# A sequential scan over seven channel states, six steps of 32 columns with one rotation matrix, in place of three doubling steps with three

## The chip, the cores and the metric

The kernel runs on all 8 cores of one Trainium2 chip. Each core takes 16 of the 128 channels; nothing is exchanged between cores. The metric is the device time of the slowest core in microseconds (us).

## The reference, cut to what matters

The input x has shape (32, 128, 2048): batch, channel, time. A diagonal state-space convolution with 64 complex modes per channel runs along time; its result is masked by a length per batch row, and goes through a quantized feed-forward layer over the 2048 time points as features; the input is added at the end.

```python
K = 2.0 * jnp.einsum('hn,hnl->hl', Ct, jnp.exp(dtA[:, :, None] * arange(L))).real
y = irfft(rfft(u, n=2 * L) * rfft(K, n=2 * L)[None], n=2 * L)[..., :L] + u * D[:, None]
y = y * (arange(L)[None, :] < length[:, None])[:, None, :]
...
gate_out = _quant_gemm(qg, sg, w_gate, s_wgate)   # 2048 -> 1024
up_out = _quant_gemm(qu, su, w_up, s_wup)         # 2048 -> 1024
inter = clip(silu(gate_out) * up_out, -10, 10).astype(bfloat16)
out = x + _quant_gemm(qi, si, w_down, s_wdown)    # 1024 -> 2048
```

## The kernel before, in words

A core's 16 channels go in `GROUPS` = 4 groups of 4 channels (`CPG`), so a group has 4 x 32 = 128 rows (channel, batch), numbered g = 0 to 3 (m or i where the feed-forward part is meant). Time is cut into 8 super-blocks of 256 points.

**Convolution.** Within a super-block it is a product with a Toeplitz table (`within`, `tab_t`, L1427 and L1430). What earlier super-blocks give comes through the modes' states at the 7 borders (`STATES`), 64 complex modes = 128 partitions, one column for each border and batch row: `states` (L1391) writes into PSUM (`s_ps`, or `mm_ps` for group 1) what each super-block alone adds to its border, 224 columns a channel. Then the scan adds to each border what comes from the borders before it, and `from_states` (L1440) turns the finished states into outputs.

**The scan.** States are used as a high and a low f16 part (`xst`): `high_states` on ACT (L699) rounds the PSUM value, `low_states` on DVE (L1081) takes the rest. Before the change the scan has 3 doubling steps (`double(g, n)`, L1404): step n adds to borders 2^n and later what stands 2^n borders before, rotated by lambda^(256*2^n). A step is 12 matmuls (4 channels x 3 products of high and low parts) of 192, 160 and 96 columns. The finished borders are rounded in 4 pieces (`SPLITS`: 6, 4, 2 and 3 borders of 4 x 32 columns = 768, 512, 256 and 384 elements). Each step needs matrices of its own, made by `rotation(g, j)`: two instructions of 512 elements, on POOL (L590) or DVE (L1136).

**Feed-forward part.** `turn_y` and `turn_q` transpose, `scaled`, `largest`, `scale` and `rounded_gate` (DVE) and `rounded_up` (POOL, L604) quantize, `gate_up(m, n)` (L1498) multiplies: n = 0, 1 with `w_gate` (`wg`), n = 2, 3 with `w_up` (`wu`), 16 matmuls of 512 columns each. `gate` (L1177), `up` (L1183), `inner` (L1193 to L1197), `largest_inner` follow on DVE, then `down(m, n)` (L1530) with `w_down` (`wd`).

**What sets the order.** Each engine's program is written out by hand. Every engine runs its list in order, and semaphores tie them. Four places matter below:

- The weights are loaded from POOL's list. `load_w(1, k)` (`w_up`, four DMAs, L450) stands behind the four `low_part(1, c)` (L476) of group 1, and each of those needs `high_part(1, c)` (L666) on ACT. The loads of `w_down` (L453) come later in the same list. SP's list has x, the tables and the scale rows (`sw_g` and others).
- `gate_up(0, 2)` is the first that needs `w_up`, `down(0, 0)` the first that needs `w_down`. `w_down`'s room holds group 1's tables before, so its load waits for group 1's convolution.
- `within(i, 1)` reuses the PSUM bank that `up(i - 2, 1)` empties: it waits for `u_scaled` (L1418).
- `make_d(3)` on POOL (three instructions of 1024 elements, L570 and L574) writes into `tab_b` and into the room of group 0's rotation matrices (`lam0`), so it waits for group 2's last scan step.

```python
def high_states(g, n):
    a, b = SPLITS[n]
    ...
        act.wait_ge(step_done[g % 2], STEPS * (g // 2) + n)
```

Of the kernel before, what the change touches and what calls it, by code (L numbers as in the profile page):

```python
# [1656 lines left out]
```

## Time and profile before

| | us |
|---|---|
| median of 3 runs (lowest to highest) | 229.36 (228.22 to 230.33) |
| span of the profiled execution (core 1, the slowest) | 229.2 |
| spans of the 8 cores | 224.0 to 229.2 |
| PE busy | 167.0 (73%) |
| DVE busy | 177.1 (77%) |
| ACT busy | 90.4 (39%) |
| POOL busy | 106.7 (47%) |

The span runs from the first to the last instruction of a core. The time of the profiled execution is not given beside its span; the timed runs' median lies 0.2 us above the span, so 229.2 stands for both. Busy shares are means over stages with different limits: the first 30 us prepare powers and exponentials on DVE and POOL, then come the convolution of groups 0 and 1, then a stage in which the feed-forward part of one group runs beside the convolution of a later one, and a tail of feed-forward work alone.

### The profile page before, as it was taken

Reading aid. Unit: us, or ns where it says so; the run is one execution under the profiler, and the core shown is the slowest. Engines: PE = TensorE matmul, PEld = TensorE weight load, DVE = VectorE, ACT = ScalarE, POOL = GpSimd, SP = SyncE. Lnnn points to the kernel's source line nnn. Section 1 sums busy time; section 2 is a strip of 40 time slices with the busy share of each in tenths; the row PEclk is TensorE's granted clock in tenths of the full one; section 3 lists DMA queues with packets and bytes.
Section 4 is the critical chain, followed back from the end, with each engine's and each line's share of the span. In section 5 each row is a group of like instructions: output and inputs, shape, how many; then the busy total and the mean of one; then the engine's idle time right before and its main releaser. Section 6 shows DMA issues by size and latency. Waiting matters only on the chain.

```text
span 229.2 us, 3145 instructions; the slowest of 8 cores (224.0 to 229.2 us)
## 1 busy us (share of the span) xinstructions
PE 167.0 (73%) x1162; PEld 99.8 (44%) x1162; DVE 177.1 (77%) x318; ACT 90.4 (39%) x127; POOL 106.7 (47%) x122
## 2 busy tenths in 40 slices
PE   0000691865569999905958849999999999999992
PEld 0000151653257796502526615556585454544441
DVE  5999999999986999980499168792858997928843
ACT  2153102681104897840252931538182037450300
POOL 7659769999800699702380090744000003000292
PEclk9999996799558999985797988999999999999998
DMA  4999999937999999999999963454000238500054
GB/s 89 184 189 183 236 234 142 200 53 126 183 211 212 140 192 229 155 185 147 201 193 180 166 175 127 78 147 144 0 3 0 92 84 165 213 3 0 0 204 162
DMA packets 17200, 32.24 MB, mean 141 GB/s; under 512 B 1698, under 2 KB 6050, under 8 KB 16546
## 3 DMA queue, kind: packets, MB, share of 16 engines
q0 software_dynamic: 5312, 12.58, 37.7%
q1 hardware_dynamic: 11874, 19.47, 30.8%
q8 instruction: 9, 0.15, 0.3%
q14 instruction: 5, 0.04, 0.1%
HBM read 40.41 MB, written 4.22 MB: 195 GB/s over the span
## 4 chain that ended last, share of the span: by engine, by line
PE 40%; DVE 28%; issue 8%; ACT 7%; DMA 7%; POOL 5%; another core or an unknown queue 4%; DVEq 0%; ACTq 0%; POOLq 0%
PE mm_ps L1498 9%; PE y_ps L1498 9%; DMA qT<-x_conv 5%; PE y_ps L1440 4%; PE y_ps L1427 3%; DVE wd L1136 3%; POOL u L476 3%; PE s_ps L1530 3%; ACT qT L725 2%; DVE lam L1136 2%; PE s_ps L1404 2%; DVE amax L1155 2%; DVE xs L867 2%; ACT y L707 2%
## 5 line engine op out<-in xcount | busy, mean ns | idle before, releaser
L1498 PE MATMUL y_ps<-wu,qT 128*128 128x512 bf16 x128 | 31.5, 406 | 8.6 <-DMA wu<-w_up 8.6
L1498 PE MATMUL mm_ps<-wg,qT 128*128 128x512 bf16 x128 | 28.6, 379 | 0.0
L604 POOL TENSOR_SCALAR xs<-xs,rs 128x2048 f32<-128x2048 f32 x4 | 7.9, 1977 | 41.8 <-DVE rs L1164 41.8
L476 POOL TENSOR_TENSOR u<-x_stage,u 128x512 f16<-128x512 f32 x8 | 9.9, 1248 | 33.2 <-ACT u L666 33.1
L1148 DVE TENSOR_TENSOR xs<-tp_ps,inv_gu 128x1024 f32<-128x1024 bf16 x16 | 18.6, 1217 | 8.3 <-PE tp_ps L1457 8.3
L1537 PE MATMUL y_ps<-u,ident 128*128 128x512 f16 x18 | 7.1, 568 | 23.6 <-POOL xs L531 23.6
L1498 PEld LDWEIGHTS y_ps<-wu,qT 128*128 128x128 bf16 x128 | 12.9, 104 | 24.6 <-DMA wu<-w_up 8.8
L590 POOL TENSOR_TENSOR lam<-i,lam 128x512 f16<-128x512 f16 x16 | 19.8, 1263 | 0.0
L1183 DVE SCALAR_TENSOR_TENSOR xs<-y_ps,sc,sw_u 128x512 f32<-128x512 f32 x8 | 6.0, 748 | 17.7 <-PE y_ps L1498 17.7
L707 ACT ACTIVATE y<-y_ps 128x512 bf16<-128x512 f32 x16 | 9.5, 596 | 24.9 <-PE y_ps L1440 24.9
L1498 PEld LDWEIGHTS mm_ps<-wg,qT 128*128 128x128 bf16 x128 | 12.4, 98 | 13.9
L1155 DVE TENSOR_REDUCE amax<-xs 128x1 f32<-128x2048 f32 x8 | 18.2, 2278 | 0.1
L725 ACT ACTIVATE qT<-tp_ps 128x1024 bf16<-128x1024 bf16 x12 | 11.6, 1020 | 13.0 <-PE tp_ps L1480 13.0
L1530 PE MATMUL mm_ps<-wd,tab_t 128*128 128x512 bf16 (+1 forms) x56 | 13.7, 400 | 3.6 <-DMA wd<-w_down 3.6
L657 POOL TENSOR_TENSOR inv_gu<-xo,inv_gu 128x512 f32<-128x512 f32 x4 | 5.0, 1276 | 24.3 <-DVE xo L1233 24.3
L1427 PE MATMUL y_ps<-u,tab_t 128*128 128x512 f16 x36 | 11.4, 431 | 5.7 <-DVE xs L1183 3.4
L1537 PEld LDWEIGHTS y_ps<-u,ident 128*128 128x128 f16 x18 | 2.2, 131 | 27.2 <-issue 26.9
L720 ACT ACTIVATE q_gate<-xs 128x1024 bf16<-128x1024 f32 x8 | 8.0, 1048 | 12.2 <-DVE xs L1169 12.2
L699 ACT ACTIVATE xst<-s_ps,sign 128x768 f16<-128x768 f32 (+3 forms) x12 | 7.9, 656 | 11.3 <-PE s_ps L1404 6.7
L1404 PE MATMUL s_ps<-xst,lam 128*128 128x192 f16 (+2 forms) x108 | 8.9, 236 | 4.4 <-DVE xst L1081 4.3
L1530 PE MATMUL y_ps<-wd,tab_t 128*128 128x512 bf16 x48 | 11.0, 379 | 0.0
L1081 DVE SCALAR_TENSOR_TENSOR xst<-s_ps,sign,xst 128x768 f16<-128x768 f32 (+3 forms) x12 | 8.5, 708 | 3.1 <-ACT xst L699 3.1
(245 smaller groups left out, 402.9 us busy)
## 6 DMA issues: line engine op xcount, KB each, us to landing
wg<-w_gate POOLq DMA_DIRECT2D x4, 1024.0 KB, 29.2
wu<-w_up POOLq DMA_DIRECT2D x4, 1024.0 KB, 40.2
wd<-w_down POOLq DMA_DIRECT2D x4, 1024.0 KB, 36.8
x_stage<-x_conv SPq DMA_DIRECT2D x10, 256.0 KB, 10.1
inv_gu<-x_tok SPq DMA_DIRECT2D x2, 1024.0 KB, 10.1
out<-inv_gu SPq DMA_DIRECT2D x7, 256.0 KB, 2.4
qT<-x_conv SPq DMA_DIRECT2D x6, 256.0 KB, 11.2
tab_t<-kpad SPq DMA_DIRECT2D x3, 512.0 KB, 7.1
```

Source lines behind the costliest of these rows:

```text
L476: pool.tensor_tensor(out=u_of[g][:, c, 1, :], in0=x_slots[slot_of(n)], in1=u_of[g][:, c, 0, :], op=ALU.subtract).then_inc(u_lo, 1)
L590: pool.tensor_tensor(out=lam_of[g][:, j % 2, v, :, :, :].rearrange("p c f n -> p (c f) n"), in0=i64[:, :].unsqueeze(1).to_broadcast([P, 2 ...
L707: act.activation(y[:, :, c, :], y_ps[:, c % 2, :].rearrange("p (i b) -> p i b", b=B), ACT.Copy, scale=1.0 / KSCALE).then_inc(y_ready, 1)
L725: act.activation(qT[:, n // 2, 8 * (n % 2):8 * (n % 2) + 8, :].rearrange("p k t -> p (k t)"), qT_ps[i][n], ACT.Copy).then_inc(qT_sb, 1)
L1136: dve.tensor_tensor(out=lam_of[g][:, j % 2, v, :, :, :].rearrange("p c f n -> p (c f) n"), in0=i64[:, :].unsqueeze(1).to_broadcast([P, 2 * ...
L1148: last = dve.tensor_tensor(out=xs[:, g, part], in0=tp_ps[:, half, :], in1=inv_gu[:, g, part], op=ALU.mult)
L1155: dve.tensor_reduce(amax[:, g:g + 1], xs[:, g, :], axis=AX.X, op=ALU.max, apply_absolute_value=True).then_inc(amax_ready, 1)
L1404: last = pe.matmul(s_of[g][:, c, B * d:SCOLS], lam_of[g][:, n % 2, w, c, :, :].rearrange("p f n -> p (f n)"), xst_of[g][:, v, c, 0:SCOLS - ...
L1427: pe.matmul(y_ps[:, s, :], tab_t_g[:, c, w, 0:P], u[:, c, v, :], start=(w == 0 and v == 0), stop=False, skip_group_check=True)
L1498: last = pe.matmul(gu_ps[n], qT[:, g, k, :], w[:, k, 512 * half:512 * half + 512], start=(k == 0), stop=(k == NB - 1))
L1530: last = pe.matmul(dn_ps[m][n][:, 0:width], qiT_of[m % 2][:, k, :], wd[:, k, first:first + width], start=(k == 0), stop=(k == KIN - 1))
L1537: pe.matmul(y_ps[:, 1, :], ident16[:, :], u0[:, 0, 0, :], start=True, stop=True, skip_group_check=True)
```

## The change

The scan becomes sequential. Step n (0 to 5) takes border n, once finished, rotates it by lambda^256 and adds it to border n + 1: 12 matmuls of 32 columns. One rotation matrix a group serves all six steps. Each of the 7 borders is rounded by itself (128 elements each on ACT and on DVE). `STEPS` is 6, `NPOW` 9 in place of 11.

```diff
 def double(g, n):
-    pe.wait_ge(lam_ready[g % 2], 2 * (STEPS * (g // 2) + n + 1))
-    pe.wait_ge(x_lo[g % 2], 4 * (g // 2) + n + 1)
-    d = 2 ** n
+    pe.wait_ge(lam_ready[g % 2], 2 * (g // 2) + 2)
+    pe.wait_ge(x_lo[g % 2], STATES * (g // 2) + n + 1)
     for c in range(CPG):
         for w, v in PARTS:
-            last = pe.matmul(s_of[g][:, c, B * d:SCOLS],
-                             lam_of[g][:, n % 2, w, c, :, :].rearrange("p f n -> p (f n)"),
-                             xst_of[g][:, v, c, 0:SCOLS - B * d], ...)
+            last = pe.matmul(s_of[g][:, c, B * n + B:B * n + 2 * B],
+                             lam_of[g][:, w, c, :, :].rearrange("p f n -> p (f n)"),
+                             xst_of[g][:, v, c, B * n:B * n + B], ...)
 def high_states(g, n), low_states(g, n):
-    a, b = SPLITS[n]
+    a, b = n, n + 1
```

Rotations: POOL makes 3 (groups 0, 2, 3; 6 instructions) where it made 8 (16 instructions), DVE 1 (2 instructions) where it made 4 (8 instructions). `make_d(3)` gets a room of its own (`d_last`) and no longer waits for group 2's scan:

```diff
+d_last = sb("d_last", [P, 2 * CPG * SUPER], F16)
 make_d(g):
     pool.wait_ge(s_done, CPG * g)
-    pool.wait_ge(step_done[(g - 1) % 2], STEPS * ((g - 1) // 2 + 1))
```

The steps of groups 2 and 3 are spread over the feed-forward products; `gate_up` takes a step into its middle:

```diff
+    if step is not None and k == NB // 2 - 1:
+        double(m + 2, step)
...
-    gate_up(0, 0)
-    double(2, 0)
+    gate_up(0, 0, 0)
     turn_q(0, 1)
-    gate_up(0, 1)
-    double(2, 1)
-    gate_up(0, 2)
+    gate_up(0, 1, 1)
     double(2, 2)
+    gate_up(0, 2, 3)
+    double(2, 4)
     turn_q(1, 0)
-    gate_up(0, 3)
+    gate_up(0, 3, 5)
```

In the loop (groups 1 and 3) the four calls are `gate_up(i - 1, n, (0, 1, 3, 5)[n])`, with `double(i + 1, 2)` and `double(i + 1, 4)` behind n = 1 and n = 2.

ACT's list at the start of group 1, before. `wd<-qT` are `high_part(1, 2)` and `high_part(1, 3)`, `tab_b<-y_ps` is `turned_b(1)`, `xst<-s_ps` are pieces of group 0's states:

```order
L699 ACTIVATE xst<-s_ps,sign 128x4x192 [waits s_done]
L682 ACTIVATE wd<-wd 128x4x256 [waits d1_ready,d_ready]
L666 ACTIVATE wd<-qT 128x512 [waits x_in2]
L666 ACTIVATE wd<-qT 128x512 [waits x_in3]
L699 ACTIVATE xst<-s_ps,sign 128x4x128 [waits step_done0]
L688 ACTIVATE tab_b<-y_ps 128x1024 [waits bT_done] x2
```

The same place after:

```order
L686 ACTIVATE xst<-s_ps,sign 128x4x32 [waits s_done]
L669 ACTIVATE wd<-wd 128x4x256 [waits d1_ready,d_ready]
L686 ACTIVATE xst<-s_ps,sign 128x4x32 [waits step_done0]
L653 ACTIVATE wd<-qT 128x512 [waits x_in2]
L686 ACTIVATE xst<-s_ps,sign 128x4x32 [waits step_done0]
L675 ACTIVATE tab_b<-y_ps 128x1024 [waits bT_done] x2
L686 ACTIVATE xst<-s_ps,sign 128x4x32 [waits step_done0]
L653 ACTIVATE wd<-qT 128x512 [waits x_in3]
```

`high_part(1, 3)` stood behind no scan step; now it stands behind `turned_b(1)` and three rounded borders that wait for scan steps.

DVE's list around `gate_up(0, 2)`, before: the piece of group 2's states, then `largest(1, 1)`, `scale(1, 1)`, `up(0, 0)` (L1183), `inner(0, 0)`:

```order
L1177 SCALAR_TENSOR_TENSOR xs<-mm_ps,sc,sw_g 128x512 [waits gu_done]
L1081 SCALAR_TENSOR_TENSOR xst<-s_ps,sign,xst 128x4x64 [waits x_hi0]
L1155 TENSOR_REDUCE amax<-xs 128x1 [waits xs_ready]
L1161 TENSOR_SCALAR sc<-amax 128x1 [waits amax_ready]
L1164 RECIPROCAL rs<-sc 128x1 [waits sc_ready]
L1183 SCALAR_TENSOR_TENSOR xs<-y_ps,sc,sw_u 128x512 [waits gu_done]
```

And after:

```order
L1171 SCALAR_TENSOR_TENSOR xs<-mm_ps,sc,sw_g 128x512 [waits gu_done]
L1081 SCALAR_TENSOR_TENSOR xst<-s_ps,sign,xst 128x4x32 [waits x_hi0]
L1149 TENSOR_REDUCE amax<-xs 128x1 [waits xs_ready]
L1155 TENSOR_SCALAR sc<-amax 128x1 [waits amax_ready]
L1158 RECIPROCAL rs<-sc 128x1 [waits sc_ready]
L1081 SCALAR_TENSOR_TENSOR xst<-s_ps,sign,xst 128x4x32 [waits x_hi0]
L1177 SCALAR_TENSOR_TENSOR xs<-y_ps,sc,sw_u 128x512 [waits gu_done]
```

The first L1081 row is now border 4 of group 2, which needs `double(2, 3)` in the middle of `gate_up(0, 2)`; the second is border 5, which needs `double(2, 4)` behind it. Before, the one L1081 row needed only `double(2, 1)`, ahead of `gate_up(0, 2)`.

PE's list at that place, after (`tp_ps<-ident,q_gate` is `turn_q(1, 0)`; L1501 is `gate_up`, L1407 a scan step):

```order
L1407 MATMUL s_ps<-xst,lam 128x32 x12
L1501 MATMUL y_ps<-wu,qT 128x512 x8
L1407 MATMUL s_ps<-xst,lam 128x32 x12
L1501 MATMUL y_ps<-wu,qT 128x512 x8
L1407 MATMUL s_ps<-xst,lam 128x32 x12
L1483 MATMUL tp_ps<-ident,q_gate 128x128 x16
```

The two groups of 16 matmuls with `wu` and the one scan step between them have become halves with four scan steps around and inside them.

## Rows read from the trace of the kernel before

**Rows 1.** The page, part 2: DMA engines' busy tenths in 40 slices of 5.73 us.

```profile
DMA  4999999937999999999999963454000238500054
```

**Rows 2.** The chain of waits, core 1, 97 to 165 us: start, length, what.

```profile
97.06 8.55 another core or an unknown queue
105.65 6.53 PE y_ps L1498 x16
...
150.81 0.99 PE s_ps L1404 x12
...
155.25 0.83 PE s_ps L1404 x12
...
160.43 0.51 PE s_ps L1404 x12
```

**Rows 3.** Timeline of PE, core 1: start, busy, what, idle before and releaser.

```profile
121.42 1.14 PE L1427 MATMUL y_ps<-u,tab_t 128*128 128x512 f16 x3 [3.42 <-DVE xs L1183]
...
134.72 5.31 PE L1530 MATMUL mm_ps<-wd,tab_t 128*128 128x512 bf16 x16 [3.60 <-DMA wd<-w_down]
```

**Rows 4.** Timeline of PE on core 4.

```profile
107.69 5.32 PE L1498 MATMUL y_ps<-wu,qT 128*128 128x512 bf16 x16 [10.66 <-DMA wu<-w_up]
...
133.23 2.97 PE L1530 MATMUL mm_ps<-wd,tab_t 128*128 128x512 bf16 x13
```

**Rows 5.** Spans and granted clock of the cores, core 4.

```profile
core 4: 226.8 us, clock 0.911
```

**Rows 6.** Timeline of POOL, core 1.

```profile
39.82 6.62 POOL L590 TENSOR_TENSOR lam<-i,lam 128x512 f16<-128x512 f16 x4
46.40 3.25 POOL L476 TENSOR_TENSOR wd<-x_stage,wd 128x512 f16<-128x512 f32 x2
49.61 2.72 POOL L476 TENSOR_TENSOR wd<-qT,wd 128x512 f16<-128x512 f32 x2
52.28 3.03 POOL L450 DMA_DIRECT2D wu<-w_up  x4
...
112.83 1.91 POOL L570 TENSOR_TENSOR tab_b<-z_all,es 128x1024 f32<-128x1024 f32 x1 [8.29 <-PE s_ps L1404]
...
117.13 2.41 POOL L574 TENSOR_TENSOR tab_b<-tab_b,lam 128x1024 f32<-128x1024 f32 x1
```

**Rows 7.** Timeline of ACT, core 1.

```profile
48.06 0.63 ACT L666 ACTIVATE wd<-qT 128x512 f16<-128x512 f32 x1 [0.86 <-DMA qT<-x_conv]
...
49.35 1.94 ACT L688 ACTIVATE tab_b<-y_ps 128x1024 f16<-128x1024 f16 x2
...
113.16 1.94 ACT L725 ACTIVATE qT<-tp_ps 128x1024 bf16<-128x1024 bf16 x2 [13.00 <-PE tp_ps L1480]
```

**Rows 8.** Windows of core 1; the last two numbers are DMA share and GB/s.

```profile
48.00:52.00 4.00, 3.22 (x44) 2.85 (x42) 3.45 (x6) 3.56 (x5) 4.00 (x3) 1.00 0.41 52
52.00:56.00 4.00, 1.75 (x18) 1.38 (x16) 4.00 (x3) 0.90 (x1) 4.00 (x6) 1.00 0.76 118
```

**Rows 9.** Instruction groups with shapes apart, core 1: busy us, mean ns.

```profile
L1081 DVE SCALAR_TENSOR_TENSOR xst<-s_ps,sign,xst 128x768 f16<-128x768 f32 x3 | 3.0, 1007 | 1.5 <-ACT xst L699 1.5
...
L1081 DVE SCALAR_TENSOR_TENSOR xst<-s_ps,sign,xst 128x256 f16<-128x256 f32 x3 | 1.4, 477 | 1.1 <-ACT xst L699 1.1
...
L699 ACT ACTIVATE xst<-s_ps,sign 128x256 f16<-128x256 f32 x3 | 1.4, 462 | 0.0
```

**Rows 10.** Timeline of DVE, core 1.

```profile
8.58 0.33 DVE L915 SCALAR_TENSOR_TENSOR xs<-xs 128x176 f32<-128x176 f32 x1
...
113.06 2.23 DVE L1193 TENSOR_TENSOR xs<-xs 128x512 f32<-128x512 f32 x1
...
120.01 0.60 DVE L1081 SCALAR_TENSOR_TENSOR xst<-s_ps,sign,xst 128x384 f16<-128x384 f32 x1
120.54 0.73 DVE L1183 SCALAR_TENSOR_TENSOR xs<-y_ps,sc,sw_u 128x512 f32<-128x512 f32 x1
...
160.47 0.75 DVE L1183 SCALAR_TENSOR_TENSOR xs<-y_ps,sc,sw_u 128x512 f32<-128x512 f32 x1 [2.88 <-PE y_ps L1498]
161.32 0.69 DVE L1193 TENSOR_TENSOR xs<-xs 128x512 f32<-128x512 f32 x1
...
163.12 0.61 DVE L1081 SCALAR_TENSOR_TENSOR xst<-s_ps,sign,xst 128x384 f16<-128x384 f32 x1
```

More of the change, by code:

```diff
@@ L40 @@
 KROW = PAD + SUPER
-NPOW = 11
+NPOW = 9
 LOG_C, NC_E = 5, 32
@@ L148, in program @@
         tab_c_of = [tab_c1 if g == 1 else tab_c0[:, :, :, :] for g in range(GROUPS)]
-        lam_of = [lam1 if g == 1 else lam0[:, :, :, :, :, :] for g in range(GROUPS)]
+        lam_of = [lam1 if g == 1 else lam0[:, :, :, :, :] for g in range(GROUPS)]
         xst_of = [xst1 if g == 1 else xst0[:, :, :, :] for g in range(GROUPS)]
@@ L628, in _ @@
             low_part(2, 3)
-            rotation(2, 0)
+            rotation(2)
             pool.wait_ge(conv_done, 2 * CPG)
@@ L757, in _ @@
             act.wait_ge(zis_ready, 1)
-            lams = slice(NPOW - STEPS, NPOW)
             top, low = slice(0, HALF), slice(HALF, P)
             for rows, f, src, factor in ((top, 0, zr, 1.0), (low, 0, zi, 1.0), (top, 1, zi, 1.0), (low, 1, zr, -1.0)):
-                last = act.activation(lam16[rows, 0, :, :, f], src[rows, lams, :], ACT.Copy, scale=factor)
+                last = act.activation(lam16[rows, 0, :, f], src[rows, NPOW - 1, :], ACT.Copy, scale=factor)
             last.then_inc(lam16_hi, 1)
@@ L1254, in _ @@
             mask(0, 0)
+            low_states(0, 3)
+            low_states(0, 4)
             low_states(1, 0)
-            low_states(0, 3)
+            low_states(0, 5)
+            low_states(1, 1)
+            low_states(0, 6)
             mask(0, 1)
-            rotation(1, 2)
-            low_states(1, 1)
+            low_states(1, 2)
+            low_states(1, 3)
             mask(1, 0)
-            low_states(1, 2)
+            low_states(1, 4)
             mask(1, 1)
-            low_states(1, 3)
+            low_states(1, 5)
+            low_states(1, 6)
             scaled(0, 0)
@@ L1317, in _ @@
                 gate(i - 1, 0)
+                if more:
+                    low_states(i + 1, 2)
                 gate(i - 1, 1)
                 if more:
-                    low_states(i + 1, 2)
+                    low_states(i + 1, 3)
+                    low_states(i + 1, 4)
                 up(i - 1, 0)
@@ L1482, in turn_q, with gate_up @@
                     last.then_inc(qT_done, 1)
-            def gate_up(m, n):
+            def gate_up(m, n, step=None):
                 g, half = n // 2, n % 2
@@ L1601, in _ @@
                 for n in range(4):
-                    gate_up(i - 1, n)
-                    if more and n < STEPS:
-                        double(i + 1, n)
+                    gate_up(i - 1, n, (0, 1, 3, 5)[n] if more else None)
+                    if more and n in (1, 2):
+                        double(i + 1, 2 * n)
                     if n == 1:
```

131 lines of the change are left out of this document (69 added, 62 removed).

## The prediction, made before the changed kernel ran

> **What bounds the kernel now.** I read the chain of waits first. Its longest step that is no work lies at 97.06 us: PE stands for 8.55 us until `w_up` has landed and starts `gate_up(0, 2)` at 105.65 [rows 2]. The timeline of PE shows two more stops behind it: 3.42 us at 121.42, where `within(2, 1)` waits for `up(0, 1)` on DVE, and 3.60 us at 134.72, where `down(0, 0)` waits for `w_down` [rows 3]. The DMA slices explain the two weight waits: the engines are nearly full from 57 to 126 us, after a dip from 46 to 57 us [rows 1], in which POOL has not yet issued `w_up` (first issue 52.28, rows 6). So up to 134.7 us two arrivals govern core 1: call them T = 105.65 (`w_up`) and W = 134.72 (`w_down`). Whatever makes the front shorter only lengthens the wait for T. Core 4 is different: T is 107.69 there, and `down(0, 0)` starts at 133.23 without a wait, so its end follows T by 25.5 us of work [rows 4]; its span is 226.8 [rows 5]. From 147 to 165 us PE runs without a stop, and the scan steps of group 3 (0.99, 0.83 and 0.51 us) stand on the path [rows 2].
>
> **The change, part by part.** The sum is made against the span of 229.2, which lies 0.2 under the median shown, and I add the 0.2 at the end.
>
> *Preparation.* Two powers fewer take 32 of 176 elements from some 24 DVE instructions in a row like L915 [rows 10]. The slope of L1081 is (1007 - 477) / 512 = 1.04 ns an element [rows 9], so 33 ns each, 0.8 us. The gain moves everything to about 50 us forward.
>
> *When `w_up` is issued.* Before, POOL made 4 rotation instructions from 39.82 for 6.62 us (1.65 each), then the four `low_part(1, c)`; it was never free, and the issue came at 52.28 [rows 6]. After, two of the rotations are gone, 3.3 us. But ACT holds `high_part(1, 3)` (at 48.06 before, rows 7) behind `turned_b(1)` and borders 1 to 3. `turned_b(1)` started at 49.35 and took 1.94 [rows 7]; it needs `low_c(1)` and `turn_b(1)` as before. With 0.8 saved in front, and one more border rounded ahead of it, it ends near 50.8. Border 3 takes ACT 0.35 (462 ns at 256 elements less the slope), `high_part(1, 3)` 0.6, `low_part(1, 3)` 1.2 to 1.4 (2.72 / 2, rows 6): issue at about 53.0, 0.7 us later than before. Bounds: 50.0 if the borders cost nothing (2.3 earlier), 55 if each border's round trip through PE, ACT and DVE (about 2 us) is exposed. The lost time falls where the DMA share is 0.41 to 0.76 [rows 8], and the table and x loads on SP's queue go out slightly earlier. I take +0.5 us for T and for W; bounds -2.3 and +2.5. The x loads of group 3 and the residual rows now reach the queue before W too and can take part of its tail; that is inside the upper bound.
>
> *The rest of the front.* Six rotation instructions less on DVE and shorter steps bring PE to `gate_up(0, 2)` some 5 us earlier, I estimate. Cover: the wait for T, 8.55 us before [rows 2]. Worth nothing. If group 2's scan were late there, this cover would still hold 10 us.
>
> *Behind T.* This is a new wait. DVE's list has border 4 of group 2 ahead of `largest(1, 1)`, and border 4 needs `double(2, 3)`, which PE reaches only in the middle of `gate_up(0, 2)`. At the low clock (6.53 us for 16, rows 2) that is T + 3.3, with the step T + 4. Then ACT 0.4, DVE 0.4, `largest` and `scale` 2.6: T + 7.4. Only then can POOL do `rounded_up(1)` (2 us) and start `make_d(3)` at T + 9.4; so the room of its own that the change gives `make_d(3)` does not let it run during the wait for `w_up`. Border 5 waits on ACT behind `turn_q(1, 0)`'s copies, which ended at 115.10 = T + 9.45 [rows 7]; with two scan steps more on PE, T + 10.7 with the border's ACT part, T + 11.1 with DVE's. So `up(0, 0)`, which ran at T + 6.55, starts at T + 11.1. `inner(0, 0)` begins at T + 12 and again meets `make_d(3)` (T + 9.4 to T + 15.6), though only its last two instructions. Before, it took 113.06 to 120.01, 6.95 us, beside all three [rows 6, 10]; alone it takes 161.32 to 163.12, 1.8 us [rows 10]. I take 4.7. Border 6 adds 0.35, `up(0, 1)` 0.75: done at T + 17.9, where it was 121.27 = T + 15.6. So everything behind `within(2, 1)` is 2.3 us later, counted from T. On core 1 this is still covered: PE was ready for `down(0, 0)` at 131.1 (134.72 - 3.60, rows 3), now at 133.9, and W is 135.2. On core 4 nothing covers it: 226.8 + 0.5 + 2.3.
>
> *Group 3's scan, 147 to 165 us.* PE pays 6 x 12 matmuls of 32 columns. The 96-column step costs 0.51, 42.5 ns a matmul [rows 2]; streaming alone (0.99 - 0.51 over 12 x 96 columns = 0.42 ns a column) would be 13 ns. I take 34 ns, nearer the row: 0.41 a step, 2.45 in all against 0.99 + 0.83 + 0.51 = 2.33: +0.1; bounds -1.4 and +0.7 (even +1.5 if a step with so few columns ran at 53 ns). The Trainium skill ("TensorE: Matmul & The Clock Gate", section "Wait — 56ns, not 53.3ns?") puts a floor of about 25 ns under the start-to-start time, which it also gives for 32 columns. By that figure the six steps would be 1.8 us and this term -0.5 instead of +0.1; no row before has a bf16 or f16 matmul this short.
> The waits: borders 1 to 4 come in time, since half a `gate_up` (1.7 us) lies between steps. Border 5 does not. It stands in DVE's list behind `up(1, 0)` and `inner(1, 0)`, which start when `gate_up(1, 2)` ends (E): 160.47 to 163.12 before, so it is done at E + 3.05. PE reaches `double(3, 5)` at E + 0.4 + 1.7 = E + 2.1. It stands 1.0 us. No weight wait follows, so on every core this comes through: +1.1 with the term above.
>
> *Sum.* Core 1: 229.2 + 0.5 + 1.1 = 230.8. Core 4: 226.8 + 0.5 + 2.3 + 1.1 = 230.7. The slowest core: 230.8, and 0.2 more for the median: 231.0, 0.7% over 229.36. A measurement of this kernel can tell about 1% from no change, so this is within it.
>
> **Rivals.**
> *A, `w_up` goes out earlier.* The borders on ACT cost little and x of group 1 is there at 48 us, so the removed rotations count: issue 2.3 us earlier, T and W 2.3 earlier. For it: the DMA engines have room at 48 to 56 us [rows 8]. Against: three scan round trips stand ahead of `high_part(1, 3)`. Time: 229.4 - 2.3 + 1.1 = 228.2. If border 5 is in time as well and the steps are as cheap as their columns (-1.4): 229.4 - 2.3 - 0.5 = 226.6, faster.
> *B, the DVE chain behind T decides on all cores.* If `inner(0, 0)` meets the whole of `make_d(3)` again (6.95 us, not 4.7), `up(0, 1)` ends at T + 20.1, 4.5 later than before. Core 1 starts `down(0, 0)` at 131.1 + 0.5 + 4.5 = 136.1, core 4 ends at 226.8 + 0.5 + 4.5 + 1.1 = 232.9: with 0.2, 233.1. It decides as soon as PE is ready after W. For it: the cover on core 1 is only 1.3 us in my sum, none on core 4. Against: `make_d(3)` has a start of 2.6 us on `inner`.
> *C, short matmuls are dear.* At 53 ns the six steps cost 3.8 us, 1.5 more than before: 229.4 + 0.5 + 1.0 + 1.5 = 232.4.
>
> **How the numbers follow.** My forecast, 0.42; its own range 229.6 to 232.2. A at 228.2, 0.15; A with all hidden, 226.6, 0.10. B 0.22, C 0.07; something I don't see, 0.04. Faster by over 1% (below 227.1) takes A's last case and a little: 0.12. Slower by over 1% (above 231.7): B, C and the upper fifth of the forecast, 0.38. Within: 0.50. The range leaves out the fastest case and what lies beyond B: 227.8 to 233.5.
>
> **What would show it.** In the profile of after: `wu`'s first issue near 53 us, PE's wait for `w_up` grown from 8.6 to some 14 us and T near 106; L1183's first row near T + 11 with L1193 to L1197 still stretched by POOL's L569 and L573; the PE wait in front of `within(2, 1)` still there (3 to 4 us); on the core that was last a short wait for `w_down` left; a wait of about 1 us on PE in the middle of the last `gate_up(1, 3)`; short steps of 0.4 us. Wrong: an issue of `wu` before 51 us, `make_d(3)` done before T, no stop in `gate_up(1, 3)`, or a step over 0.55 us.

## The result, and the profile after

The changed kernel took 233.35 us (median of 4 runs, 232.89 to 234.35) against 229.85 us for the one before (228.22 to 231.0, 4 runs): a ratio of 1.0178 with a 95% interval of 1.0132 to 1.0225. The same file, run again later, gave 1.0163 [1.0107, 1.0219]. The forecast of 231.0 us, within 1% of no change, was wrong; the time lies in the range given with it. A measured time is 1.7 to 2.4 us above the span of the slowest core wherever both are on record, so the execution of before whose rows were read (span 229.2) was itself a long one, near 231.2; a median of 229.4 belongs to a span near 227.4.

The cores of after, their spans and granted clocks:

```profile
core 0: 226.9 us, clock 0.942
core 1: 223.8 us, clock 0.937
...
core 4: 224.0 us, clock 0.920
...
core 7: 231.2 us, clock 0.934
```

The spread is the first thing to see: 7.4 us between the fastest and the slowest core, where before had 5.2 (224.0 to 229.2). In some executions of any of these kernels the cores of one die run longer at a lower granted clock; the ratios and averages leave them out, and the profiled execution of `behind`, below, is one of them. Over the others the two kernels compare so (the repeat of after, 6 executions, beside 15 of before on the same chip): the slowest core 231.4 against 227.7, the mean of the eight 227.9 against 225.2. So of the 3.7 us on the slowest core 2.7 are in the mean of the cores, and 1.0 is a wider scatter.

POOL on core 7, the slowest (columns as in rows 6), with `w_up`'s issue and `make_d(3)`:

```profile
48.35 1.16 POOL L476 TENSOR_TENSOR wd<-qT,wd 128x512 f16<-128x512 f32 x1 [1.44 <-ACT wd L653]
52.75 1.15 POOL L476 TENSOR_TENSOR wd<-qT,wd 128x512 f16<-128x512 f32 x1 [3.24 <-ACT wd L653]
53.84 3.03 POOL L450 DMA_DIRECT2D wu<-w_up  x4
...
116.01 1.96 POOL L596 TENSOR_SCALAR xs<-xs,rs 128x2048 f32<-128x2048 f32 x1 [29.40 <-DVE rs L1158]
117.95 1.90 POOL L569 TENSOR_TENSOR tab_b<-z_all,es 128x1024 f32<-128x1024 f32 x1
119.83 2.35 POOL L569 TENSOR_TENSOR d_last<-z_all,es 128x1024 f32<-128x1024 f32 x1
122.25 2.40 POOL L573 TENSOR_TENSOR tab_b<-tab_b,d_last 128x1024 f32<-128x1024 f32 x1
```

POOL now stands idle twice for ACT's halves of `x` (1.44 and 3.24 us), which [rows 6] didn't have, and `w_up` goes out at 53.84, on the eight cores from 52.4 to 54.6 (before 51.8 to 53.7). PE on the same core:

```profile
108.89 3.36 PE L1501 MATMUL y_ps<-wu,qT 128*128 128x512 bf16 x8 [15.97 <-DMA wu<-w_up]
112.08 0.45 PE L1407 MATMUL s_ps<-xst,lam 128*128 128x32 f16 x12
112.38 1.89 PE L1501 MATMUL y_ps<-wu,qT 128*128 128x512 bf16 x8
...
117.78 0.45 PE L1407 MATMUL s_ps<-xst,lam 128*128 128x32 f16 x12 [0.59 <-DVE xst L1081]
...
126.27 1.44 PE L1430 MATMUL y_ps<-u,tab_t 128*128 128x512 f16 x3 [5.32 <-DVE xs L1177]
...
135.43 3.62 PE L1536 MATMUL mm_ps<-wd,tab_t 128*128 128x512 bf16 x16
...
145.66 1.89 PE L1501 MATMUL mm_ps<-wg,qT 128*128 128x512 bf16 x8
148.82 0.45 PE L1407 MATMUL s_ps<-xst,lam 128*128 128x32 f16 x12 [1.27 <-DVE xst L1081]
...
153.04 0.45 PE L1407 MATMUL s_ps<-xst,lam 128*128 128x32 f16 x12 [0.30 <-DVE xst L1081]
...
163.36 0.45 PE L1407 MATMUL s_ps<-xst,lam 128*128 128x32 f16 x12 [1.16 <-DVE xst L1081]
...
165.39 0.81 PE L1430 MATMUL y_ps<-u,tab_t 128*128 128x512 f16 x3
```

Read beside [rows 2 to 4]. T is 108.89 here and lies between 100.0 and 108.9 on the eight cores (before 102.3 to 108.1). `within(2, 1)` starts at T + 17.4 (before T + 14.2 to 15.8). `down(0, 0)` starts at T + 26.5 without a wait, and on no core of after does it wait for `w_down`, where before six of the eight waited 1.4 to 5.1 us. From `gate_up(1, 0)` to `within(3, 0)` there are 19.7 us (165.39 - 145.66) with three stops; before it was 16.8 to 17.0 on the six cores that had waited for `w_down` and 17.4 to 17.6 on the two others. From `within(3, 0)` to PE's last matmul it is 60.4 us in both kernels.

The loads of `w_down` go out sooner than before. POOL on core 1 of before, and on core 7 of after:

```profile
86.15 1.49 POOL L453 DMA_DIRECT2D wd<-w_down  x2
...
91.60 1.49 POOL L453 DMA_DIRECT2D wd<-w_down  x2
```

```profile
81.11 1.49 POOL L453 DMA_DIRECT2D wd<-w_down  x2
...
85.14 1.47 POOL L453 DMA_DIRECT2D wd<-w_down  x2
```

On the eight cores it is 80.1 to 81.3 and 84.2 to 85.3, and before it was 84.9 to 87.1 and 90.4 to 92.6: the convolution of group 1, which frees the room, ends sooner, and a rotation less stands between the two pairs of loads.

DVE on core 7, behind T:

```profile
112.97 0.35 DVE L1081 SCALAR_TENSOR_TENSOR xst<-s_ps,sign,xst 128x128 f16<-128x128 f32 x1 [17.39 <-ACT xst L686]
113.24 2.27 DVE L1149 TENSOR_REDUCE amax<-xs 128x1 f32<-128x2048 f32 x1
...
117.28 0.35 DVE L1081 SCALAR_TENSOR_TENSOR xst<-s_ps,sign,xst 128x128 f16<-128x128 f32 x1 [1.38 <-ACT xst L686]
117.55 0.74 DVE L1177 SCALAR_TENSOR_TENSOR xs<-y_ps,sc,sw_u 128x512 f32<-128x512 f32 x1
118.40 2.01 DVE L1187 TENSOR_TENSOR xs<-xs 128x512 f32<-128x512 f32 x1
120.44 2.02 DVE L1189 TENSOR_SCALAR xs<-xs 128x512 bf16<-128x512 f32 x1
122.49 2.71 DVE L1191 TENSOR_TENSOR xs<-xs,inv_i 128x512 f32<-128x512 bf16 x1
125.12 0.34 DVE L1081 SCALAR_TENSOR_TENSOR xst<-s_ps,sign,xst 128x128 f16<-128x128 f32 x1
125.39 0.73 DVE L1177 SCALAR_TENSOR_TENSOR xs<-y_ps,sc,sw_u 128x512 f32<-128x512 f32 x1
```

The first row is border 4: DVE was idle for 17.39 us and could have done `largest(1, 1)` in it, but the border stands first and needs T. So `rounded_up(1)` and `make_d(3)` start only at T + 7.1 and T + 9.1, and `inner(0, 0)` (118.40 to 125.20) meets nearly the whole of `make_d(3)`: 6.8 us where it takes 1.8 alone [rows 10]. The kernel before has the same meeting (6.95 us).

### The profile page after: what moved, and what is told of

It is laid out like the page before. It is cut to its first block, busy times and chain, and to the rows that moved or that the text cites. A ratio compares the mean times of both kernels' runs of the same rounds, so it can differ in the third digit from the quotient of the medians.

```text
span 231.2 us, 3448 instructions; the slowest of 8 cores (223.8 to 231.2 us)
## 1 busy us (share of the span) xinstructions
PE 158.9 (69%) x1306; PEld 95.3 (41%) x1306; DVE 164.0 (71%) x322; ACT 89.5 (39%) x139; POOL 94.6 (41%) x112
## 4 chain that ended last, share of the span: by engine, by line
DVE 37%; PE 31%; ACT 9%; issue 8%; another core or an unknown queue 7%; DMA 5%; SPq 1%; DVEq 0%
PE y_ps L1501 7%; PE mm_ps L1501 6%; DVE xs L1142 6%; DVE amax L1149 6%; DMA qT<-x_conv 5%; ACT qT L712 3%; PE s_ps L1536 3%; DVE wd L1069 2%; PE y_ps L1430 2%; PE s_ps L1407 2%; ACT y L694 2%; DVE xst L1081 2%; PE mm_ps L1395 2%; PE y_ps L1536 1%
## 5 line engine op out<-in xcount | busy, mean ns | idle before, releaser
L1501 PE MATMUL y_ps<-wu,qT 128*128 128x512 bf16 x128 | 30.7, 392 | 16.0 <-DMA wu<-w_up 16.0
L596 POOL TENSOR_SCALAR xs<-xs,rs 128x2048 f32<-128x2048 f32 x4 | 7.9, 1973 | 71.1 <-DVE rs L1158 71.1
L1501 PE MATMUL mm_ps<-wg,qT 128*128 128x512 bf16 x128 | 29.1, 379 | 0.0
L1081 DVE SCALAR_TENSOR_TENSOR xst<-s_ps,sign,xst 128x128 f16<-128x128 f32 x21 | 7.2, 345 | 30.0 <-ACT xst L686 29.9
L1501 PEld LDWEIGHTS y_ps<-wu,qT 128*128 128x128 bf16 x128 | 12.2, 100 | 29.8 <-DMA wu<-w_up 16.1
L686 ACT ACTIVATE xst<-s_ps,sign 128x128 f16<-128x128 f32 x21 | 7.7, 365 | 30.3 <-PE s_ps L1407 26.3
L1501 PEld LDWEIGHTS mm_ps<-wg,qT 128*128 128x128 bf16 x128 | 12.1, 98 | 13.2
L694 ACT ACTIVATE y<-y_ps 128x512 bf16<-128x512 f32 x16 | 9.5, 597 | 18.0 <-PE y_ps L1443 17.9
L1407 PE MATMUL s_ps<-xst,lam 128*128 128x32 f16 x216 | 8.2, 177 | 9.7 <-DVE xst L1081 9.7
L1430 PE MATMUL y_ps<-u,tab_t 128*128 128x512 f16 x36 | 10.3, 398 | 5.3 <-DVE xs L1177 5.3
L1407 PEld LDWEIGHTS s_ps<-xst,lam 128*128 128x128 f16 x216 | 7.4, 96 | 14.3 <-issue 11.3
L1536 PE MATMUL mm_ps<-wd,tab_t 128*128 128x512 bf16 (+1 forms) x56 | 12.1, 364 | 0.0
L1177 DVE SCALAR_TENSOR_TENSOR xs<-y_ps,sc,sw_u 128x512 f32<-128x512 f32 x8 | 6.0, 746 | 6.2 <-PE y_ps L1501 6.2
## 6 DMA issues: line engine op xcount, KB each, us to landing
inv_gu<-x_tok SPq DMA_DIRECT2D x2, 1024.0 KB, 10.7
```

The lines of the kernel that those rows point to most:

```text
L694: act.activation(y[:, :, c, :], y_ps[:, c % 2, :].rearrange("p (i b) -> p i b", b=B), ACT.Copy, scale=1.0 / KSCALE).then_inc(y_ready, 1)
L1081: dve.scalar_tensor_tensor(out=xst_of[g][:, 1, :, B * a:B * b], in0=s_of[g][:, :, B * a:B * b], scalar=sign[:, 0:1], in1=xst_of[g][:, 0, : ...
L1407: last = pe.matmul(s_of[g][:, c, B * n + B:B * n + 2 * B], lam_of[g][:, w, c, :, :].rearrange("p f n -> p (f n)"), xst_of[g][:, v, c, B * ...
L1430: pe.matmul(y_ps[:, s, :], tab_t_g[:, c, w, 0:P], u[:, c, v, :], start=(w == 0 and v == 0), stop=False, skip_group_check=True)
L1501: last = pe.matmul(gu_ps[n], qT[:, g, k, :], w[:, k, 512 * half:512 * half + 512], start=(k == 0), stop=(k == NB - 1))
L1536: last = pe.matmul(dn_ps[m][n][:, 0:width], qiT_of[m % 2][:, k, :], wd[:, k, first:first + width], start=(k == 0), stop=(k == KIN - 1))
```

## The experiments

All of them only reorder instructions. They ran on three chips, on which before itself took 229.4 to 232.0 us, so each ratio is against before on the same chip; a time read from two profiles can differ by 1 to 2 us for that reason alone. "Slowest" and "mean" are the span of the slowest core and the mean span, each minus before's. Stretch is `gate_up(1, 0)` to `within(3, 0)`, in the profiled execution, as are the columns in between (range of the eight cores; where the stretch has one figure, some cores show up to 0.3 less).

| run | ratio [95%] | slowest, mean | within(2,1) - T | wait for w_down | stretch |
|---|---|---|---|---|---|
| after_again | 1.0163 [1.0107, 1.0219] | +3.7, +2.7 | 17.3 to 17.7 | none | 19.7 |
| issue | 0.9991 [0.9948, 1.0034] | -0.5, +0.2 | 17.5 to 17.7 | 0 to 3.5 | 17.6 to 19.7 |
| behind | 1.0133 [1.0046, 1.0219] | +3.1, +2.2 | 11.9 to 12.7 | 4.7 to 8.9 | 17.8 |
| pool_only | 1.0030 [0.9976, 1.0083] | +1.1, +0.3 | 13.0 to 13.8 | 1.9 to 4.0 | 17.8 |
| dve_only | 1.0084 [1.0044, 1.0125] | +2.0, +1.0 | 12.0 to 12.7 | 3.9 to 7.1 | 17.8 |
| scan3 | 1.0009 [0.9963, 1.0055] | +0.4, -0.1 | 17.5 to 17.7 | 0 to 0.3 | 16.7 |
| all3 | 1.0009 [0.9967, 1.0052] | +0.1, +0.5 | 12.1 to 17.2 | 4.0 to 10.7 | 16.7 |
| issue_pool_scan3 | 1.0012 [0.9968, 1.0056] | 0.0, 0.0 | 12.8 to 13.8 | 4.9 to 9.7 | 16.7 |
| before_early | 1.0071 [1.0032, 1.0110] | +1.7, +2.7 | 13.9 | none | 17.6 |
| early | 1.0136 [1.0092, 1.0179] | +3.1, +4.0 | 14.2 | none | 19.7 |
| early_pool | 0.9971 [0.9940, 1.0002] | -0.9, +0.3 | 11.9 | none | 19.7 |
| early_behind | 1.0018 [0.9986, 1.0049] | +0.4, +1.4 | 12.8 to 13.5 | none | 19.7 |
| early_scan3 | 1.0005 [0.9978, 1.0032] | 0.0, +0.9 | 14.2 | none | 16.7 |
| early_all3 | 0.9867 [0.9822, 0.9912] | -3.1, -2.1 | 12.8 to 13.5 | none | 16.7 |
| early_pool_scan3 | 0.9816 [0.9769, 0.9864] | -4.1, -3.2 | 11.9 | none | 16.7 |
| mid_all3 | 0.9939 [0.9912, 0.9966] | -1.2, -0.8 | 12.8 | none | 16.7 |

### Three suspects, one at a time, in the changed kernel

**issue**: ACT rounds `x`'s last row block ahead of border 2's step.

```diff
             high_part(1, 2)
+            high_part(1, 3)
             high_states(0, 2)
             turned_b(1)
             high_states(0, 3)
-            high_part(1, 3)
```

> The changed kernel, with high_part(1, 3) on ACT ahead of high_states(0, 2), turned_b(1) and high_states(0, 3), and nothing else. It takes the scan borders from in front of the issue of w_up. Theory 1 (w_up is issued late because of the borders on ACT, and the time follows T): first issue of wu near 50.5 us in place of 53.8, T 1 to 3 us earlier on the median of the cores, ratio to before 1.005 to 1.013 in place of 1.018. Rival (T is set by the total of bytes in the DMA engines, not by when w_up starts): issue earlier, T and the ratio within 0.3% of before the edit.

`w_up` went out at 49.7 to 51.0 instead of 52.4 to 54.6, T was 101.7 to 105.5, and the ratio fell from 1.0163 to 0.9991 (intervals that don't touch), further than the theory said. The spread of the spans shrank from 7.8 to 4.0 us: of the 4.2 us on the slowest core 2.6 are in the mean. `down(0, 0)` started at 132.0 to 133.9, and five of the eight cores waited for `w_down` again. This run shows within itself what the wait is good for: on the five cores that waited the stretch is 17.6 to 17.8 us, on the three that did not it is 19.7.

**scan3**: in group 3's scan, steps 0 and 5 are moved behind whole `gate_up` calls, and DVE's and ACT's parts of borders 1, 2 and 6 change places with `largest`, `gate`, `silu` and `up(1, 1)`.

```diff
-                    gate_up(i - 1, n, (0, 1, 3, 5)[n] if more else None)
-                    if more and n in (1, 2):
-                        double(i + 1, 2 * n)
+                    gate_up(i - 1, n, (None, 1, 3, None)[n] if more else None)
+                    if more:
+                        double(i + 1, (0, 2, 4, 5)[n])
```

> The changed kernel, with the steps of group 3 (147 to 165 us) laid out so that DVE and ACT are in time: step 0 behind gate_up(1, 0) in place of its middle, step 5 behind gate_up(1, 3) in place of its middle, border 1 on DVE ahead of largest(2, 1), border 2 ahead of gate(1, 0), up(1, 1) ahead of border 6, border 2 on ACT ahead of both silu. Theory 1 (group 3's scan costs 2.7 us of waits on PE, 1.27 + 0.30 + 1.16, and all of it comes through): the stretch from the first matmul of gate_up(1, 0) to within(3, 0) goes from 19.7 to 17 us, ratio to before 1.006 to 1.010 in place of 1.018. Rival (DVE is the bound there, PE's waits only show it, and the time is lost again in the DVE work of 170 to 190 us): PE's waits go, ratio above 1.014.

PE's rows for the six steps on core 7 of this run:

```profile
145.63 0.46 PE L1407 MATMUL s_ps<-xst,lam 128*128 128x32 f16 x12
147.66 0.46 PE L1407 MATMUL s_ps<-xst,lam 128*128 128x32 f16 x12
149.85 0.45 PE L1407 MATMUL s_ps<-xst,lam 128*128 128x32 f16 x12
152.76 0.46 PE L1407 MATMUL s_ps<-xst,lam 128*128 128x32 f16 x12
154.79 0.46 PE L1407 MATMUL s_ps<-xst,lam 128*128 128x32 f16 x12
158.55 0.45 PE L1407 MATMUL s_ps<-xst,lam 128*128 128x32 f16 x12
```

No row has a bracket, so no step waits; the stretch is 16.7 us, less than before's 17.0, and the ratio falls by 1.5% to 1.0009, below the 1.006 to 1.010 of the theory. The mean of the cores falls by 2.8 us. The three stops of 1.27, 0.30 and 1.16 us in after are 2.7 of the 3.0 us.

**behind**: `make_d(3)` goes ahead of `rounded_up(1)` on POOL. On DVE `largest(1, 1)` goes ahead of border 4, border 5 behind `inner(0, 0)` and border 6 behind `up(0, 1)`.

```diff
-            rounded_up(1)
             make_d(3)
+            rounded_up(1)
...
-            low_states(2, 4)
             largest(1, 1)
             scale(1, 1)
-            low_states(2, 5)
+            low_states(2, 4)
             up(0, 0)
             inner(0, 0)
-            low_states(2, 6)
+            low_states(2, 5)
             up(0, 1)
+            low_states(2, 6)
```

> The changed kernel, with two lists put in another order behind the arrival of w_up (T) and nothing else: POOL makes make_d(3) ahead of rounded_up(1), and DVE does largest(1, 1) and scale(1, 1) ahead of border 4 of group 2 and up(0, 1) ahead of border 6. Theory 1 (PE's path behind T is set by DVE's list, which stands behind a scan step in the middle of gate_up(0, 2)): make_d(3) runs while PE waits for w_up, L1187 to L1191 of inner(0, 0) take 1.8 us in place of 6.7, PE's wait of 5.3 us ahead of within(2, 1) falls under 1 us, and down(0, 0) comes to wait for w_down again, so only 1.5 to 3 us of the 5 come through: ratio to the kernel before 1.005 to 1.012 in place of 1.018. Rival (the arrival of w_up and w_down alone decides, the rest of the list is cover): the ratio stays at 1.018.

On PE of core 1 in this run:

```profile
109.38 3.39 PE L1501 MATMUL y_ps<-wu,qT 128*128 128x512 bf16 x8 [16.30 <-DMA wu<-w_up]
...
137.49 6.41 PE L1536 MATMUL mm_ps<-wd,tab_t 128*128 128x512 bf16 x16 [8.02 <-DMA wd<-w_down]
...
150.48 0.74 PE L1395 MATMUL s_ps<-u,tab_b 128*128 128x224 f16 x6 [0.41 <-POOL u L476]
```

`within(2, 1)` came 5 us sooner, and the time was hardly better: 1.0133, with a wide interval. PE got to `down(0, 0)` before the weights, stood 8.02 us, and then ran the next stretch slowly. The profile of before has the same behind its wait of 3.60 us. Windows from `down(0, 0)` to `gate_up(1, 0)`, of before core 1 and after core 7 (the number behind POOL's is the granted clock):

```profile
134.72:147.20 12.48, 12.07 (x73) 6.61 (x74) 8.74 (x11) 3.09 (x4) 4.78 (x4) 0.86 0.45 130
```

```profile
135.43:145.66 10.23, 10.23 (x75) 6.17 (x73) 10.06 (x12) 5.08 (x8) 7.41 (x6) 1.00 0.60 153
```

The same work takes 12.5 us at a mean granted clock of 0.86 (the engine had stood before it) and 10.2 at 1.00. In `all3`, core 1, a wait of 8.52 us is followed by 13.7 us at 0.78, of which 0.40 is a stop for `u`.

**all3**: the three together.

> The three edits of behind, issue and scan3 together in the changed kernel. Theory 1 (three separate losses that add up, 1.018 is about 0.8 us from T, 1 to 3 from behind T, 2.7 from group 3's scan): the sequential scan is no slower than the doubling one once its steps are in time; ratio to before 0.983 to 0.998. Rival (one of them is only hidden by the next, or the total of the DMA work holds the stage up to 134 us): ratio 1.000 to 1.010.

1.0009: nothing on top of `issue` or `scan3` alone, as the rival said. PE waits 4.0 to 10.7 us for `w_down`, W stays at 130 to 135, and the work from there to `gate_up(1, 0)` takes up to 13.7 us. The arrival of `w_down` is a floor here, and the low clock after the wait takes the rest. (The 17.2 in the table is core 4, where PE also stood 4.10 us for group 2's `tab_t`; the other seven have 12.1 to 13.2.)

### Taking the arrivals out of the way

**early**: POOL issues `w_up`'s loads ahead of `rotation(0)`, at 38.5 to 40.2 us; **before_early** does the same to the kernel before; **early_all3** has `early`, `issue`, `behind` and `scan3`; **after_again** is the changed kernel unchanged.

```diff
+            for k in range(0, NB, 4):
+                load_w(1, k)
             rotation(0)
             for c in range(CPG):
                 low_part(1, c)
-            for k in range(0, NB, 4):
-                load_w(1, k)
```

> The changed kernel itself once more, beside the others of this set. Every theory: ratio to before 1.013 to 1.022; it gives the interval that the other ratios are read against. On the traces of its cores: w_up issued at 52 to 55 us, down(0, 0) 26.5 to 28 us behind T, 19.7 us from gate_up(1, 0) to within(3, 0).

> The changed kernel with the four loads of w_up on POOL ahead of rotation(0), at about 40 us in place of 53.8, and nothing else. In the changed kernel the DMA share is 0.12, 0.53 and 0.72 in the three windows of 4 us from 44 to 56 us, so 6.5 us of the engines' time are unused. Theory 2 (the arrivals T and W are set by the bytes ahead of them and by the time in which the engines have nothing to do): T and W 4 to 6 us earlier, w_down not waited for, ratio to before 0.992 to 1.003. Rival (the shared rate of the eight cores, or what lands beside w_up, sets T): T moves by less than 2 us and the ratio stays at 1.010 or more.

> The early issue of w_up and the three edits of all3 in one kernel. all3 alone gave 1.001 and left PE 6 to 10 us waiting for w_down. Theory 2: with W 4 to 6 us earlier the edits behind T show at last, ratio to before 0.972 to 0.985, gu10 behind down(0, 0) still 12 to 13.5 us where PE had waited. Rival (w_down's landing is fixed by its own issue behind group 1's convolution): W stays at 130 to 134 us and the ratio at 0.995 to 1.002.

> The kernel before, with three doubling steps, and the four loads of w_up on POOL ahead of rotation(0, 0), nothing else. It tells whether the early issue is a gain of the doubling scan as well. Theory 2: T and W 3 to 5 us earlier as in the changed kernel, ratio to before 0.980 to 0.990, so the changed kernel with the same edit is 1 to 2% slower than this one, by its waits behind T and in group 3. Rival (only the changed kernel's front is short enough to use it): ratio 0.997 to 1.003.

PE in `early`, core 4, has its long wait elsewhere now:

```profile
76.63 1.46 PE L1430 MATMUL y_ps<-u,tab_t 128*128 128x512 f16 x3 [14.75 <-DMA tab_t<-kpad]
```

Neither weight is waited for on any core. The kernel tables arrive late instead, the whole front ends at about 110 us (T is now the start of `gate_up(0, 2)` without a wait), and the spread of the spans falls to about 3.5 us. That is no gain by itself (`early` 1.0136, `before_early` 1.0071, where the theory had T 3 to 6 us earlier and both ratios near or below 1), but in this form nothing hides what stands behind T, and the two kernels can be compared with that cover gone. `within(2, 1)` comes at T + 14.2 against T + 13.9, but `down(0, 0)` 23.6 us behind T against 23.8 (means of the eight cores), so the change costs nothing there. The stretch is 19.7 against 17.6, so it costs 2.1 us there, and T is 0.9 earlier. The slowest cores differ by 1.4 us (+3.1 and +1.7) and the ratios by 0.65%. `early_all3` is faster than both kernels (0.9867), and PE waits for `w_down` on no core.

**mid_all3** puts the loads between the two places, behind the first `low_part` of group 1.

> The changed kernel with all three reorderings and w_up's loads issued behind the first low_part of group 1, at about 43 us: between its old place (53) and the place ahead of rotation(0) (39), where the tab_t tables came 15 us late. If the tables are late only because w_up's 4 MB stand ahead of them in the DMA engines, a part of that wait goes (up to 10 us before tab_t instead of 16.8), T is 105 to 108 instead of 110, nothing waits for w_up, and the time is 0.975 to 0.985 of before. If the tables lose to w_up wherever it overlaps them, T stays at 110 and the ratio at 0.987. Where w_down becomes the floor again, PE waits 1 to 4 us before down(0,0) and the clock takes the rest back: 0.99.

`w_up` went out at 43.6 to 45.4. PE waited 10.3 to 18.3 us for `tab_t` (mean 14.0, in `early` 14.8), on core 0 until 79.66, and T was 109.5 to 113.7 where `early_all3` had 108.7 to 111.9. The first theory (T at 105 to 108) fell: the later issue made the front no shorter, and the ratio is 0.7% above `early_all3`'s.

### Which part behind T

**early_pool**, **early_behind** and **early_scan3** add one reordering each to `early`; early_pool has POOL's swap (the first three lines of behind's diff) and nothing else.

> early with make_d(3) ahead of rounded_up(1) on POOL, and nothing else moved: the same instructions, only the DVE pass inner(0,0) no longer meets make_d(3)'s multiplications if those are over by then. Theory (inner's 6.7 us are POOL's doing): inner under 4 us, up(0,1) 1 to 2.5 us sooner after T, ratio 1.004 to 1.010. Rival (the wait of border 4 for the doubling alone holds DVE, and the pass only fills the time): up(0,1) moves by less than 0.5 us, ratio 1.012 to 1.016.

> early and early_all3 differ by 2.7% (6 us). This run has of the three reorderings only the one behind T (make_d(3) ahead of rounded_up(1), largest(1,1) ahead of border 4). If the price behind T is real where w_down isn't waited for, down(0,0) comes at T+22 to T+24 instead of T+27 or so without it, inner takes 0.7 to 2 us, and the ratio is 1.000 to 1.005; if the whole difference lay in group 3's scan, the ratio stays at 1.013 and the stretch gate_up(1,0) to within(3,0) is at 19.7.

> early with the reordering of group 3's scan alone. Stretch gate_up(1,0) to within(3,0) 16.7 instead of 19.7 us, so 3 us of the 6 between early and early_all3: ratio 1.000 to 1.004. If the two parts add up, early_behind and early_scan3 together give 2.7% below early.

POOL and DVE of early_pool on core 4, in a fence each:

```profile
107.66 3.25 POOL L573 TENSOR_TENSOR tab_b<-tab_b,d_last 128x1024 f32<-128x1024 f32 x1
116.23 1.97 POOL L596 TENSOR_SCALAR xs<-xs,rs 128x2048 f32<-128x2048 f32 x1 [5.33 <-DVE rs L1158]
```

```profile
117.98 0.75 DVE L1187 TENSOR_TENSOR xs<-xs 128x512 f32<-128x512 f32 x1
118.77 0.43 DVE L1189 TENSOR_SCALAR xs<-xs 128x512 bf16<-128x512 f32 x1
119.23 0.69 DVE L1191 TENSOR_TENSOR xs<-xs,inv_i 128x512 f32<-128x512 bf16 x1
```

`make_d(3)` ends at 110.9, before `inner(0, 0)`, whose three instructions take 1.9 us and not 5.1 (in `early`) or 6.8 (in after). `down(0, 0)` starts at T + 19.8 where `early` has T + 23.7; the mean span falls by about 3.6 us and the ratio by 1.65%; my expectation had put it at half of that. So one swap on POOL, with DVE's order as it was, removes the whole meeting. It is no price of the change: in `before_early` the meeting is there too (`inner(0, 0)` takes 6.2 us on core 0, beside L570 and L574), and `down(0, 0)` comes as late behind T. What the change adds is that `make_d(3)`, with a room of its own, can be moved ahead. No run tries the swap in the kernel before, where `make_d(3)` has to wait for group 2's last step. `early_behind`, which also moves DVE's order, is slower than `early_pool` (1.0018, `within(2, 1)` at T + 12.8): the three moves on DVE together cost 0.9 us once `make_d(3)` is out of the way. `early_scan3` gives the 3.0 us of the stretch, 1.3% of the time.

**pool_only** and **dve_only** do the two halves of `behind` in the changed kernel itself.

> The changed kernel with make_d(3) ahead of rounded_up(1) on GpSimd, nothing else. If inner meeting make_d(3) is the price behind T, inner(0,0) takes 1.9 us instead of 6.7, within(2,1) comes at T+12 to T+13 instead of T+17.4, with border 4 still ahead of largest(1,1) on VectorE. As in `behind`, PE then reaches down(0,0) before w_down has landed on most cores, waits 3 to 9 us for it and runs the next stretch at the low clock, so that the time falls by no more than 1.5%: ratio 1.002 to 1.015. Rival (border 4's place is the price): within(2,1) at T+16 or later, ratio 1.014 to 1.020.

> The changed kernel with largest(1,1) and scale(1,1) ahead of border 4 on VectorE, GpSimd as it is. If the price is make_d(3) under inner, this only moves make_d(3) earlier with largest, by border 4's wait (about 2 us), inner(0,0) still meets it, within(2,1) at T+14 to T+17, ratio 1.010 to 1.018. Rival (border 4's place is the price): within(2,1) at T+12 to T+13, and a time like that of `behind`.

In both `within(2, 1)` comes at about T + 13, so the expectation for dve_only (T + 14 to 17, a meeting with `make_d(3)` all the same) was wrong. POOL of its core 0 shows why:

```profile
98.63 1.97 POOL L596 TENSOR_SCALAR xs<-xs,rs 128x2048 f32<-128x2048 f32 x1 [11.66 <-DVE rs L1158]
...
104.42 2.34 POOL L573 TENSOR_TENSOR tab_b<-tab_b,d_last 128x1024 f32<-128x1024 f32 x1
```

T is 104.45 there. With `largest(1, 1)` freed from border 4, `rounded_up(1)` and `make_d(3)` begin inside PE's wait for `w_up` and are over at 106.76, before `inner(0, 0)` starts at 111.18, which then takes 1.9 us. DVE's order and the swap on POOL are two ways to remove one collision; either is enough. In both runs PE waits for `w_down` on every core, until 124.5 to 132.0: this is when `w_down` lands in the changed kernel, where in before it was 131.3 to 134.7 on the six cores that waited.

**early_pool_scan3** and **issue_pool_scan3** put the two causes together, with `w_up` out at 39 and at 50 us.

> w_up out ahead of rotation(0), make_d(3) ahead of rounded_up(1), group 3's scan reordered. early_pool had 0.9971 and a stretch gate_up(1,0) to within(3,0) of 19.7; with 16.7 this is 3 us less: 0.984 (0.980 to 0.988), the best of all runs by 0.3% against early_all3, since within(2,1) comes at T+11.9 with largest(1,1) left behind border 4 and at T+12.8 with it ahead. If the two don't add up, 0.990.

> The same three causes undone, but w_up out only 3 us sooner than in the changed kernel (high_part(1,3) moved up), so that the tables keep their place. As all3 (1.0009) but for VectorE's order. If w_down's arrival is the floor, 0.997 to 1.003 with waits of 3 to 11 us before down(0,0); if the swapped order on VectorE was itself a cost in all3, 0.990 to 0.996.

The first is the best of all: 0.9816 [0.9769, 0.9864], 225.34 us against 229.4. Its cores:

```profile
core 0: 222.7 us, clock 0.906
...
core 6: 220.0 us, clock 0.919
```

The two causes add up: 1.65% and 1.31% of before's time singly, both against `early`, and 3.2% together. The second gives 1.0012, PE again waiting 4.9 to 9.7 us for `w_down`. The same two edits are worth 3.2% on top of `early`, and nothing on top of `issue` (0.9991): it hangs on whether `w_down` has landed. That 0.9816 makes the sequential scan the better one is not shown, since no run gives the doubling kernel the same care.

## Why the prediction was wrong

*The start of the sum*: 229.2 was the span of a long execution, some 1.8 us above a usual one, and the 0.2 added for the median should have been about 2. The two errors cancel. What can be compared is the growth: +1.6 us forecast for the slowest core, +3.7 measured.

*Preparation and `w_up`'s issue*: right. 53.0 was forecast, 52.4 to 54.6 measured; POOL waits for ACT behind the borders as worked out. T scatters by 9 us between cores (98.3 to 107.6 in the repeat), so a shift of 0.5 us in it can't be read from one execution. Rival A did not come by itself; `issue` made an earlier issue by hand, and it was worth 1.7%.

*The front is worth nothing*: right for `w_up`, for which PE's wait grew to 15.97 us on core 7. But the shorter front also sent `w_down`'s loads out 5 to 7 us sooner, and the sum had no term for that.

*Behind T*: the sum was right, the parts were not. `up(0, 1)` was forecast done at T + 17.9 and was at T + 17.2. `up(0, 0)` ran at T + 8.7, not T + 11.1: ACT's copies ahead of border 5 were over by T + 8.1, where I had added two scan steps to the T + 9.45 of before; and "I take 4.7" for `inner(0, 0)` was too little: it met the whole of `make_d(3)`, as rival B's condition said. The two errors nearly cancel. `down(0, 0)` starts at T + 26.5 to T + 28.1; on the two cores of before that had no wait for `w_down` it was T + 25.2 and T + 25.5. Rival B's 233.1 us lies close to the result, but by luck: the DVE chain behind T does decide on all cores, and yet `up(0, 1)` was 1.6 us later than before, counted from T, and not 4.5.

*"On core 1 this is still covered"*: this is the step that failed. I had W move with `w_up`, by +0.5 to 135.2, with 1.3 us of its wait left. `w_down` was waited for on no core; `down(0, 0)` began at 128.1 to 135.4. In `pool_only` and `dve_only`, where PE does wait for it, `w_down` landed at 124.5 to 132.0 (131.3 to 134.7 before, in an execution about 1.5 us longer than usual). That it landed sooner because it was issued sooner is likely, but no run moves `w_down`'s loads alone. What the lost wait cost was not where I looked for it. In the mean of the eight cores `gate_up(1, 0)` starts at 142.5, and before at 144.3 in that longer execution (mean span 226.7 against 225.2), so at about 142.8 in a usual one. The wait gave way to work, and PE no longer runs slowly behind it (10.2 us where core 1 had 12.5). The price comes afterwards: the wait had given DVE time, and without it DVE comes late to group 3.

*The scatter*, 1.0 us of the 3.7 on the slowest core, had no term in the sum. It does not come from the lost wait for `w_down`: in `dve_only` every core waits for it, and the slowest core is still 3.3 us above the mean of the eight, as in after (3.5). It goes with when `w_up` is issued. The slowest core is 3.0 to 3.5 us above the mean in the runs with an issue at 52 to 55 us, 2.4 to 2.5 in before (51.8 to 53.8), 1.8 to 2.4 with an issue at 50 to 51, and 1.2 to 2.1 with one at 38 to 45.

*Group 3's scan*: this term of the sum was mis-sized, as a consequence. I had +1.1. It is +0.8 where `w_down` is waited for (17.8 in pool_only, dve_only and behind against 17.0, with the one stop of 1.16 for border 5 that was forecast as 1.0) and +2.1 to +2.7 where it isn't, since borders 0 and 1 then come late too (1.27 and 0.30 us). "Borders 1 to 4 come in time" missed border 1, and border 0 was not looked at. 19.7 - 17.1 = 2.6 is as much as the 2.7 us in the mean, and `scan3`, which removes these stops, brings the mean back to before's (-0.1).

*The short matmuls*: rival C was wrong, and my 34 ns was too much. A step and the next matmul group start 0.30 us apart (112.08 and 112.38), 25 ns for each of 12; the six steps cost 1.8 us and the term is -0.5. By the floor that the Trainium skill gives ("TensorE: Matmul & The Clock Gate", section "Wait — 56ns, not 53.3ns?") it would be just this; the trace agrees.

What stays open: why the arrivals of `w_up` scatter by up to 9 us between cores that issue it within 2.2 us (after: T 100.0 to 108.9), and why this shrinks with an earlier issue. Nor do the runs show why the tables lose so much when `w_up` goes out early; they show only that they do, in all eight runs of that kind.

## What to carry to other kernels

Where an engine waits for a load, that wait is also slack for the other engines: before you let a new delay "be covered" by it, ask what lives on the slack once it is gone, and which loads a shorter part sends out sooner. Move the arrival first and then measure the edits behind it, since the same reorderings were worth 3.2% or nothing here. And look for two-operand passes on VectorE that overlap a long GpSimd pass: swapping two entries of POOL's list gave 1.65% here, on a meeting that both kernels had.
